# One ring of five in-place tiles for the experts, a fourth slot of exponentials, and new orders of the engines' items

**Profile.** One profiled execution on the slowest core, in us unless ns is written; L12 is line 12 of the kernel. 1 busy time (PEld: TensorE's weight loads), 2 busy tenths in 40 slices (PEclk: granted clock), 3 DMA queues, 4 the chain that ended last, 5 costly groups with the idle time before them and its releaser, 6 DMA issues. The chain is left out here.

```text
span 762.5 us, 12242 instructions
## 1 busy us (share of the span) xinstructions
PE 681.3 (89%) x3944; PEld 307.2 (40%) x3944; DVE 550.9 (72%) x1235; ACT 447.7 (59%) x873; POOL 254.9 (33%) x440
## 2 busy tenths in 40 slices
PE   3498998999999999999999999999999999996255
PEld 1242333325434545444345354445344354344124
DVE  7468787887688888886778888877778888312244
ACT  1223675765676757746677858465677766872211
POOL 3435211304123267235223355144232261333301
PEclk9998999999999999999999999999999999998578
DMA  8454232060031334134031414531310500301030
GB/s 201 117 95 83 37 65 48 15 161 6 3 56 26 101 120 98 34 130 71 12 65 47 145 34 82 163 68 22 40 39 22 174 2 6 133 11 35 14 126 14
DMA packets 59535, 51.83 MB, mean 68 GB/s; under 512 B 12080, under 2 KB 55888, under 8 KB 58448
## 3 DMA queue, kind: packets, MB, share of 16 engines
q1 hardware_dynamic: 59472, 51.06, 27.7%
HBM read 39.61 MB, written 8.01 MB: 62 GB/s over the span
## 5 line engine op out<-in xcount | busy, mean ns | idle before, releaser
L981 DVE TENSOR_REDUCE nmx<-psM 128x1 f32<-128x512 f32 (+3 forms) x608 | 377.0, 658 | 87.0 <-PE psM L765 70.0
L670 ACT ACTIVATE pT<-psS 128x512 f32<-128x512 f32 x576 | 317.5, 596 | 158.8 <-PE psS L788 153.3
L765 PE MATMUL psM<-KT,QT 72*128 72x512 bf16 (+3 forms) x768 | 214.2, 337 | 3.6 <-DVE nmx L981 1.9
L788 PE MATMUL psS<-QT,KT 128*128 128x512 bf16 x576 | 195.3, 386 | 3.6 <-ACT pT L670 2.3
L799 PE MATMUL psO<-pT,vx 128*32 128x512 f32 x1152 | 153.7, 606 | 0.0
L597 POOL TENSOR_TENSOR hs<-hg,cb 128x512 f32<-128x512 f32 x63 | 79.4, 1271 | 141.9 <-DVEq L1079 82.7
L765 PEld LDWEIGHTS psM<-KT,QT 72*128 72x128 bf16 x768 | 72.6, 101 | 99.3 <-DVE nmx L981 68.2
L761 PE MATMUL psM<-tri,identb 128*128 128x128 bf16 (+2 forms) x352 | 90.2, 256 | 5.0 <-DVE nmx L981 3.2
L788 PEld LDWEIGHTS psS<-QT,KT 128*128 128x128 bf16 x576 | 56.0, 98 | 76.4 <-ACT pT L670 47.9
L849 PEld LDWEIGHTS psY<-w,hs 128*128 128x128 f32 x512 | 72.5, 196 | 22.3 <-issue 16.0
L849 PE MATMUL psY<-w,hs 128*128 128x128 f32 x512 | 74.6, 281 | 7.2 <-DVE hs L1096 6.3
(11 more groups left out here) (127 smaller groups left out, 558.1 us busy)
## 6 DMA issues: line engine op xcount, KB each, us to landing
cb<-c_scr SPq DMA_DIRECT2D x8, 2304.0 KB, 8.6
QT<-q_scr SPq DMA_DIRECT2D x144, 64.0 KB
q_scr<-qp SPq DMA_DIRECT2D x8, 384.0 KB, 2.5
KT<-KT SPq DMA_DIRECT2D x8, 288.0 KB
o_scr<-osb SPq DMA_DIRECT2D x128, 18.0 KB
xt<-x SPq DMA_DIRECT2D x8, 256.0 KB, 3.5
xr<-x SPq DMA_DIRECT2D x8, 256.0 KB, 3.1
oT<-o_scr SPq DMA_DIRECT2D x8, 256.0 KB, 3.3
```

The source lines that it names most:

```text
L670: nc.scalar.activation(pT[:, n % SLOTS, :, QC * r:QC * (r + 1)], psS[:, r % 2, :].rearrange("p (h t) -> p h t", h=H), ACT.Exp, scale=float ...
L765: m = mm(ps[:, j, :], QT[0:ROW_MAX, h, P * i:P * (i + 1)], KT[0:ROW_MAX, b % 2, 0, lo:hi], start=not diagonal, stop=True, skip_group_check ...
L788: mm(psS[:, r % 2, :].rearrange("p (h t) -> p h t", h=H), KT[:, b % 2, v, P * kt:P * (kt + 1)], QT[:, :, t0:t0 + QC], start=True, stop=Tru ...
L981: v.tensor_reduce(cut[:, heads[0]:heads[-1] + 1], psM[:, n % 2, 0:len(heads) * (hi - lo)].rearrange("p (h k) -> p h k", h=len(heads)), AX. ...
```

**Starting point.**

| | before |
|---|---|
| median of 3 runs | 767.23 us (762.06 to 767.27) |
| profiled execution | 764.29 us, span 762.5 us |
| mean granted clock of TensorE | 0.964 |
| PE matmuls busy | 681.3 us (89%) |
| PE weight loads busy | 307.2 us (40%) |
| DVE (VectorE) busy | 550.9 us (72%) |
| ACT (ScalarE) busy | 447.7 us (59%) |
| POOL (GpSimd) busy | 254.9 us (33%) |

**Task.**

```python
def _sandwich(x):
    x = x + ln(attn(ln(x)))
    x = x + ln(ffn(ln(x)))

def attn(x):
    q, k, v = x @ Wq + bq, x @ Wk + bk, x @ Wv + bv      # q: 16 heads of 8; k, v: one head
    att = softmax(causal(rope(q) . rope(k) / sqrt(8)))
    return (att . v) @ Wo + bo

def ffn(x):
    probs = softmax(x @ router_w)                        # 8 experts, the top 2 kept
    h = silu(einsum('nd,edf->nef', x, w1))
    ye = einsum('nef,efd->ned', h, w2)
    routed = einsum('ne,ned->nd', combine, ye)
    gu = x @ shared_gate_up
    shared = silu(gu[:, :128]) * gu[:, 128:] @ shared_down
    return routed + sigmoid(x @ shared_gate_w) * shared
```

**Change tried.** The ten tiles th, hg, hs (three each) and shd become one ring hb of five: tanh writes a ring tile, the gate and the weighting overwrite it in place, the output matmul reads it, and the tile comes free when that output is done. pT gets a fourth slot. The orders of all engines are written anew. Items are now numbered by unit instead of by batch and half, with units of the same size and number as before; the loads for the residual become a stream (N) of their own.

```diff
-SLOTS = 3
-NU = 2 * B
+SLOTS = 4
...
+A_UNITS = [(b, HT * c, HT) for b in range(B) for c in range(2)]
+O_UNITS = [(b, HT * c, HT) for b in range(B) for c in range(2)]
...
+NU = len(O_UNITS)
...
-    st = {k: [] for k in "CLRSVMTAKOHY"}
+    st = {k: [] for k in "CLNRSVMTAKOHY"}
...
-    st["L"] += [("a_load", 0, 0), ("load_first", 0, 0), ("a_load", 0, 1), ("load_second", 0, 0), ("load_rest", 0, 0)]
+    st["L"] += [("a_load", 0, 0), ("load_first", 0, 0), ("a_load", 1, 0), ("load_second", 0, 0), ("load_rest", 0, 0)]
+    st["L"] += [("a_load", u, 0) for u in range(2, len(A_UNITS))]
+    st["N"] += [("o_load", u, 0) for u in range(NU)]
...
+        for e in range(G):
+            st["Y"] += [("o_w", u, e), ("o_y", u, e)] + ([("o_y2", u, e)] if n > 2 else [])
...
     "PE": """
...
-        YYSVOMMSHMSMSVMMSSYMYMSMSHMMSSVMMSSYMSYSVTSHSSVHSSYYSHSSVSHSSVSHSSVSSSSYYSSVSSHSSVSSYYSSVSSVSSHSSVSS
-        YSYSVSSHYVYHYYYYHYYYYHYYOOOHHOHHHYYHYYHYYHYYHYYHYYYYYYYY""",
...
+        SOMMSSOMSMVMSSHSYYSVOSSVTSSHSYYSSVSSHSSVSYYSSVSSHSSYHYSSVHSSVSHSYYSSVSSYYSSVSSHSSVSSHSSVSSSSVSYYSSYY
+        SSVSHVYYHYYYYHYYYYHYYHYYOOOHHOHHHHHYYYYHYYYYHYYHYYYYYYYY""",
     "ACT": """
...
-        SSVSHYYYSSSSSSSSSSHSSSSSSSSSSHSSSSSSSSHVHHHYYYYOOOOOOOOOOHHOHHHHHHHHYYYY""",
...
+        VHSSSHSSSSSSSSSHSSYSSYSSYYSSHSSSSSSSSHVHHHHOOOOYYYYOOOOOOHHOHHHHHHHHYYYY""",
     "DVE": """
...
-        YYYYYMMHMMMMMMMHMMMMOMMOTOMMMMHMMMMOOMMMHMMMMOMOMMHMMMMHMMMMMMMHMMMTHHYYHYYYYYYYYYHHHHHHHOHYYOOOOOOO
-        HHHYHYHYHYHYYHYHYHYYY""",
...
+        HMMYMMYMMYYYYYYYYYMMHTMMOMMHMMMMHMMMMMMOOOMMMMMMOOMMMMHMMMMOMOMMHTHHHHHHYYYYYYYYYYYHHHHHOHHYOOOYOOOO
+        HHHHHYYHYYHYYHYHYHYYY""",
...
-        th = sb("th", [P, SLOTS, BANK])
-        hg = sb("hg", [P, SLOTS, BANK])
-        hs = sb("hs", [P, SLOTS, BANK])
-        shd = sb("shd", [P, BANK])
+        hb = sb("hb", [P, RING, BANK])
...
+        def hidden(u, e):
+
+            return hb[:, (G * u + e) % RING, 0:P * O_UNITS[u][2]]
+
+        def weights(e, n):
+
+            return cb[:, n * e:n * (e + 1), :].rearrange("p i t -> p (i t)")
...
+                n = O_UNITS[u][2]
                 k = G * u + e
                 if u != LAST_U:
                     pool.wait_ge(s["cb_done"], after(16 * (u + 1)))
-                    pool.wait_ge(s["ye_ps"], after(k - SLOTS + 1))
                     pool.wait_ge(s["hg_done"], after(k + 1))
-                    pool.tensor_tensor(hs[:, e % SLOTS, :], hg[:, e % SLOTS, :], cb[:, e, :],
-                                       ALU.mult).then_inc(s["hs_done"], 1)
...
+                    pool.tensor_tensor(hidden(u, e), hidden(u, e), weights(e, n), ALU.mult).then_inc(s["hs_done"], 1)
...
-                    act.wait_ge(s["sg_done"], after(G * u + e - SLOTS + 1))
+                    act.wait_ge(s["ye_ps"], after(G * u + e - RING + 1))
                     act.wait_ge(s["h_written"], after((G + 1) * u + e + 1))
-                    copy(th[:, e % SLOTS, :], hidden_bank(u, e)[0], ACT.Tanh, scale=0.5).then_inc(s["th_done"], 1)
+                    copy(hidden(u, e), hidden_bank(u, e)[0][:, t], ACT.Tanh, scale=0.5).then_inc(s["th_done"], 1)
...
-            def gated(u, e, dst):
-
-                dve.wait_ge(s["hs_done"], after(G * u + e - SLOTS + 1))
+                c = cmb[:, 0:G * n].rearrange("p (e i) -> p e i", i=n)
+                v.reciprocal(c[:, E, :], eg[:, 0:n]).then_inc(s["cmb_done"], 1)
+                v.scalar_tensor_tensor(out=c[:, 0:E, :].rearrange("p e i -> p i e"), in0=all_(pr), scalar=0.5,
+                                       in1=all_(oh1), op0=ALU.mult, op1=ALU.mult).then_inc(s["cmb_done"], 1)
+
+            def gated(u, e):
+
+                t = slice(0, P * O_UNITS[u][2])
                 dve.wait_ge(s["th_done"], after(G * u + e + 1))
-                v.scalar_tensor_tensor(out=dst, in0=th[:, e % SLOTS, :], scalar=1.0, in1=hidden_bank(u, e)[0],
+                v.scalar_tensor_tensor(out=hidden(u, e), in0=hidden(u, e), scalar=1.0, in1=hidden_bank(u, e)[0][:, t],
                                        op0=ALU.add, op1=ALU.mult).then_inc(s["h_read"], 1)
                 dve.wait_ge(s["h_read"], after((G + 1) * u + e + 1))
-                dve.sem_inc(s["sg_done"], 1)
-
-            def o_h(b, ce, used):
-                c, e = ce
-                u = 2 * b + c
-                if e < E:
-                    gated(u, e, hg[:, e % SLOTS, :])
-                    dve.sem_inc(s["hg_done"], 1)
-                elif e == E:
-                    gated(u, e, shd[:, :])
+                dve.sem_inc(s["passed"], 1)
+
+            def o_h(u, e, used):
+                t = slice(0, P * O_UNITS[u][2])
+                if e <= E:
+                    gated(u, e)
+                    if e < E:
+                        dve.sem_inc(s["hg_done"], 1)
                 else:
                     dve.wait_ge(s["h_written"], after((G + 1) * (u + 1)))
-                    v.tensor_tensor(hg[:, E % SLOTS, :], shd[:, :], hidden_bank(u, G)[0], ALU.mult).then_inc(s["h_read"], 1)
+                    v.tensor_tensor(hidden(u, E), hidden(u, E), hidden_bank(u, G)[0][:, t], ALU.mult).then_inc(s["h_read"], 1)
                     dve.wait_ge(s["h_read"], after((G + 1) * (u + 1)))
                     dve.sem_inc(s["hg_done"], 1)
 
-            def o_w(b, ce, used):
-                c, e = ce
-                u = 2 * b + c
+            def o_w(u, e, used):
+                n = O_UNITS[u][2]
                 k = G * u + e
                 if u == LAST_U:
-                    dve.wait_ge(s["ye_ps"], after(k - SLOTS + 1))
                     dve.wait_ge(s["cb_done"], after(16 * (u + 1)))
                     dve.wait_ge(s["hg_done"], after(k + 1))
-                    v.tensor_tensor(hs[:, e % SLOTS, :], hg[:, e % SLOTS, :], cb[:, e, :],
-                                    ALU.mult).then_inc(s["hs_done"], 1)
+                    v.tensor_tensor(hidden(u, e), hidden(u, e), weights(e, n), ALU.mult).then_inc(s["hs_done"], 1)
 
...
```

More of the change, by code:

```diff
@@ L35 @@
 VW = 32
-SLOTS = 3
-NU = 2 * B
+SLOTS = 4
+RING = 5
+A_UNITS = [(b, HT * c, HT) for b in range(B) for c in range(2)]
+O_UNITS = [(b, HT * c, HT) for b in range(B) for c in range(2)]
+A_BEFORE = [sum(n for _, _, n in A_UNITS[:u]) for u in range(len(A_UNITS) + 1)]
+O_BEFORE = [sum(n for _, _, n in O_UNITS[:u]) for u in range(len(O_UNITS) + 1)]
+A_OF = {(b, i): u for u, (b, i0, n) in enumerate(A_UNITS) for i in range(i0, i0 + n)}
+O_OF = {(b, i): u for u, (b, i0, n) in enumerate(O_UNITS) for i in range(i0, i0 + n)}
+NU = len(O_UNITS)
 LAST_U = NU - 1
@@ L78, in streams @@
             st["V"] += [("V", b, n)] + ([("evac", b, i)] if kt == i else [])
[L79 to L91, removed]
+    for u, (b, i0, n) in enumerate(A_UNITS):
+        st["A"] += [("a_stat", u, 0), ("a_aggr", u, 0)] + [("a_norm", u, i) for i in range(n)]
+        st["A"] += [(x, u, 0) for x in ("a_turn", "a_q", "a_qs", "a_sum", "a_hi", "a_rest", "a_mid", "a_lo", "a_send")]
+        st["K"] += [(x, u, 0) for x in ("a_kv", "a_rope", "a_split", "a_kT", "a_kv_send")]
+    for u, (b, i0, n) in enumerate(O_UNITS):
+        st["O"] += [(x, u, 0) for x in ("o_read", "o_div", "o_inv", "o_dT", "o_aT", "o_proj", "o_st2", "o_ag2")]
+        st["O"] += [("o_n2", u, i) for i in range(n)] + [("o_x1", u, 0), ("o_st3", u, 0), ("o_ag3", u, 0)]
+        st["O"] += [("o_n3", u, i) for i in range(n)]
+        st["O"] += [(x, u, 0) for x in ("o_turn", "o_rt", "o_ex", "o_top", "o_cT", "o_cb")]
+        st["H"] += [("o_h", u, e) for e in range(G + 1)]
+        for e in range(G):
+            st["Y"] += [("o_w", u, e), ("o_y", u, e)] + ([("o_y2", u, e)] if n > 2 else [])
+        st["Y"] += [("o_st4", u, 0), ("o_ag4", u, 0)] + [("o_n4", u, i) for i in range(n)] + [("o_out", u, 0), ("o_store", u, 0)]
     return st
@@ L314, in _, with a_load @@
         def _(sp):
-            def a_load(b, c, used):
-                sp.wait_ge(s["xh_done"], after(HT * (2 * b + c - 1)))
+            def a_load(u, _, used):
+                b, i0, n = A_UNITS[u]
+                sp.wait_ge(s["xh_done"], after(A_BEFORE[max(u - 1, 0)]))
                 sp.sem_inc(s["passed"], 1)
-                sp.dma_start(xt[:, c, :, :], xb[b, c]).then_inc(s[f"x_loaded{c}"], 16)
+                sp.dma_start(xt[:, u % 2, 0:n, :], xb[b, :, i0:i0 + n]).then_inc(s[f"x_loaded{u % 2}"], 16)
             def c_mask(b, par, used):
@@ L337, in load_rest, with a_send @@
                     sp.dma_start(dst, src).then_inc(s["w_loaded"], 16)
-            def a_send(b, c, used):
-                u = 2 * b + c
-                for g in (2 * c, 2 * c + 1):
-                    sp.wait_ge(s[f"q_rows{g}"], after(NQR * b))
-                    sp.sem_inc(s["passed"], 1)
+            def a_send(u, _, used):
+                c = u % 2
+                b, i0, n = A_UNITS[u]
+                if u >= 2:
+                    b2, j0, n2 = A_UNITS[u - 2]
+                    for g in range(j0 // 2, (j0 + n2) // 2):
```

(181 more changed lines are left out.)

445 lines of the change are left out of this document (196 added, 249 removed).

**Outcome.** The edit saved 0.8% of the run time.

The changed kernel takes 759.87 us (median of 12, 756.29 to 762.24) against 765.94 us for the kernel before (median of 12 executions measured beside it): a ratio of 0.992, 95% interval 0.9901 to 0.994, 6.1 us less. The profiled execution took 759.69 us with a span of 757.9 us, 4.6 us under the span before.

What follows compares the result with a forecast made beforehand. The prediction took PE's in-order stream to set the pace in the middle, with three engines nearly in balance. From 767.2 us it took 5 for new orders and 2 for the last unit: 760 us, range 749 to 770.

Steps and rivals of the forecast that it cites:

- The ring lets two more gates and hidden layers into the wait for the combine weights: Last unit, before the first weighting: five tiles instead of three move work into the wait; PE's later work shrinks 2 us.
- The chain of small steps behind attention stays as it is: From 684 us on, where PE works 40 of 78.5 us: the chain was claimed to stay, no gain counted.
- that expert slack: Unit before the last, when attention ends: one more expert is left over, claimed to fall inside slack, no time counted.
- The fourth slot lets V lie one step further behind: Attention: V may lie one step further behind its exponentials; this removes no work, and no separate time was given.
- New orders win 5 of the 116 us that weight loads stand behind maxima and exponentials: Whole kernel's weight-load waits, 68.2 and 47.9 us: reordered M, S, V and expert items win about 5 us, the weakest term.
- The way to the other side, ring tiles that stop tanh and the exponentials: ACT: late outputs hold ring tiles, costing 0.3 us for each of 72 tanhs, 782 us; slower by over 1% had 0.13.

**Why the total was forecast right, and some of its steps were not.**

The forecast was 760 us, 749 to 770: 767.2 us for the kernel before, less 5 us won by new orders in the middle and 2 us in the last unit. The measured time is 759.87 us, but the kernel before, measured beside it, took 765.94 us, so that the gain is 6.1 us and not 7.2. The sum held partly through errors that cancel: the last unit gave a little less than its 2 us and the middle, as far as it can be told apart, less than its 5, and a span that the forecast left as it was became 2.6 us shorter. The gain is 0.8%, so that of the three outcomes the forecast's second choice came (within 1%, 0.43), just behind its first (faster by over 1%, 0.44).

**Main cause.** The whole gain comes from the orders of the items; the ring, the fourth slot and the new numbering bring none by themselves. With all orders put back the changed kernel took 766.75 us (ratio 0.9995 to before). Some two fifths of the gain lie behind the end of attention: with the old orders kept up to there and only the new end behind them the kernel took 763.36 us, ratio 0.9967 (0.9938 to 0.9996), 2.5 us less than before. The rest, 3.5 us, is the difference from there to the changed kernel's 759.87 us, and can only be put down to the orders of the middle.

**The ring lets two more gates and hidden layers into the wait for the combine weights, 2 us: right in mechanism, a little less in size.** From the first weighting of the last unit to its last statistics the trace shows 13.95 us, and 15.63 before. With only three gates there again it was 15.55 us, in the same ring of five tiles. The ring is the permission, the order the cause: with the tiles but the old orders the stretch took 15.78 us. Over all eight kernels that were traced, the four with three early gates have 15.55 to 16.43 us and the four with five 13.94 to 14.73, 1.6 us apart in the mean. In the total the gates are worth 1.4 us by the medians, with intervals that overlap.

**The chain of small steps behind attention stays as it is: wrong; this is the step that missed most.** From the end of attention to the logits of the last unit the time fell from 34.05 to 31.41 us. The norm of the experts of the unit before the last now stands behind aT, the product that opens the last unit's way out on GpSimd, by a few letters moved in the strings of three engines. With that put back the changed kernel took 765.25 us, 5.4 us more, and this span 37.28 us. The same edit alone in the kernel before took 2.1 us off this span, and its total of 764.91 us (ratio 0.9993, 0.9966 to 1.002) can't be told from no gain. So the swap is worth more in the new order: its middle leaves one more expert behind attention, and the statistics of psY come 13.14 us after its end instead of 10.18. The forecast called that expert slack. It is slack only because of the swap; without it the 5.9 us in this span take back nearly the whole gain. With the swap and the later experts together PE was also at work until just before the projection, and did it at a higher granted clock. The windows of both kernels show it, before and then after (stretch, length, busy PE, PEld, DVE, ACT, POOL, then granted clock, DMA share, GB/s):

```profile
699.00:706.00 7.00, 2.05 (x8) 1.78 (x8) 1.20 (x6) 1.50 (x4) 2.92 (x5) 0.50 0.00 0
```

```profile
699.00:706.00 7.00, 1.89 (x15) 1.53 (x14) 3.10 (x17) 0.46 (x2) 2.80 (x7) 0.92 0.00 0
```

The eight projection matmuls took 2.05 us at 0.50, which is 1.2 GHz, and 1.13 us in the changed kernel. PE had stood idle for 4.93 us ahead of them before, and for 0.15 us after. Neither half does it alone: with the swap in the kernel before PE stood 2.38 us and the eight took 2.05 us, and with the later experts but the norm put back it stood 4.92 us and they took 2.04 us.

**The fourth slot lets V lie one step further behind: wrong, and readable in advance.** No order uses even a third slot; with two slots the changed kernel took 760.01 us, the same. How far V lags behind S is written in PE's string, and counting it would have shown that the slot can't matter. The forecast gave the slot no time of its own, so the error cost its sum nothing.

**New orders win 5 of the 116 us that weight loads stand behind maxima and exponentials: not by these waits.** They are 116.4 us after and were 116.1 before. The 116 us also left out a third group, the weight loads for the mask, which stood another 82.5 us behind the maxima and now stand 81.8. The eight traces agree: in the four kernels with the old middle the three waits are 67.5 to 69.2, 47.4 to 47.9 and 82.1 to 83.7 us, in the four with the new one 72.5 to 74.6, 43.9 to 44.5 and 80.5 to 81.8 us, and their sum is 197.1 to 200.7 and 198.2 to 199.0 us. The new orders moved some 4 us of waiting from the exponentials to the maxima and gained nothing there. What the middle did gain, 3.5 us by the medians, is 0.5% of the time, and the intervals of the two kernels, 0.9938 to 0.9996 and 0.9901 to 0.994, just overlap. The traces show little of it: attention ends 1.1 us earlier after the change, which is less than the spread of 686.9 to 688.4 us between the four kernels that share the old middle. Where it comes from stays open. The Trainium skill warns in Perfetto Trace Analysis, in its opening note on judging how close a kernel is to the roofline, that matmul busy time is a bad metric because matmuls are pipelined. The trace agrees: PE shows over 97% busy in the middle of either kernel (128.70 and 126.52 of 130 us), while its weight loads stand for these waits.

**The way to the other side, ring tiles that stop tanh and the exponentials, up to 782 us:** not seen. Under the old orders the ring cost nothing (766.75 us, ratio 0.9995).

The main cause of the outcome is thus three edits of order: a new middle (3.5 us with the rest in place, mechanism open), a norm moved out of the way of the last unit (5.4 us in this kernel, about 2 in the trace of the old one), and two early gates (1.4 to 1.7 us). The three don't add up to the 6.1 us, because the middle also leaves an expert behind attention, and what the norm's place is worth depends on that.

**What to carry to other kernels.**

Before a larger buffer is credited with anything, count in the written order how many of its slots are ever live; if the order doesn't reach them, the buffer is worth zero, and here even two of four were enough. In a final chain look, on each in-order engine, for short work of the previous unit that waits for late data and stands ahead of the first item of the chain: an idle gap followed by two or three small instructions and then the chain's own item is the sign. Judge such a swap together with what else is moved, as the same edit was worth 5.4 us in one order and in another 2.1 us in the trace, too little for the total to show. And let the total over several executions decide what a single trace can't: the kernel with the old middle and the new end had the shortest traced span of all, 757.4 us, and a median 3.5 us above that of the changed kernel.

**What the runs showed of the hardware that was not expected.**

The first weighting waits for a small write of the combine weights to memory and their broadcast back. It came 16.53, 17.02 and 16.71 us after the logits in three kernels, and 15.58 to 15.71 us in the five others. In the three an instruction fetch lies in the window in which the small write is under way, and in the five none. The DMA view of the changed kernel from 723.0 to 727.2 us, packets, MB and share of the engines:

```profile
q1 hardware_dynamic: 48, 0.02, 1.9%
q8 instruction: 1, 0.02, 1.4%
```

and SyncE's issues there, the write and then the read that waits for it:

```profile
723.80 0.33 SPq L460 DMA_DIRECT2D c_scr<-cT  x1
726.16 0.33 SPq L467 DMA_DIRECT2D cb<-c_scr  x1
```

against the kernel before:

```profile
727.57 0.33 SPq L434 DMA_DIRECT2D c_scr<-cT  x1
728.99 0.33 SPq L441 DMA_DIRECT2D cb<-c_scr  x1
```

From one issue to the next it is 2.36 us instead of 1.42. The DMA view's bytes over time, in slices of 0.105 us from 0.8 us ahead of the write's issue, show the fetch (156) and the write behind it in the changed kernel,

```profile
GB/s 0 0 0 0 0 0 0 0 0 156 0 0 0 0 0 78 83 0 10 5 0 0 0 0 0 0 0 0 0 0 0 0 0 0 0 0 0 0 0 0
```

and in the kernel before the write and then the start of the broadcast:

```profile
GB/s 0 0 0 0 0 0 0 0 0 0 0 0 0 0 10 127 39 0 0 0 0 0 0 0 0 0 0 0 0 176 1404 527 527 0 176 0 0 0 0 0
```

With the fetch the write's packets spread over five slices, without it over three; in the two other kernels with a fetch there it is ten and five slices, in the four others without one two or three. The early gates aren't the reason: the old middle with five gates has 1.42 us and 15.62 us, and no fetch there. That the fetch delays the write is inferred from this agreement in eight profiled executions, one of each kernel; no run moved the fetch alone. The Trainium skill, in Runtime: NRT & Kernel Launch, section Instruction fetch mechanics, says that the sequencer fetches the next block of instructions over its own DMA queue and that the cost of crossing a block is mostly hidden. The one packet and its 0.02 MB agree with a block fetch; if the inference is right, its cost isn't hidden here for the transfer beside it, which is 0.9 us longer.
